# Vector part of the normalised edge rows scaled by ScalarE, tile by tile, in the first stage of a two-layer equivariant graph network

**Trace summary.** The page is one execution under the profiler, slowest core; times in us unless marked ns, Lnnn a source line. Parts: engine busy times, 40 slices in busy tenths (PEclk is TensorE's granted clock), DMA queues, the critical chain, the costliest instruction groups (busy, mean ns, idle before and its releaser), DMA issues. The chain is left out here.

```text
span 2464.0 us, 52479 instructions
## 1 busy us (share of the span) xinstructions
PE 2195.7 (89%) x12620; PEld 1549.5 (63%) x12620; DVE 2033.2 (83%) x6014; ACT 1393.1 (57%) x3163; POOL 1802.7 (73%) x1974
## 2 busy tenths in 40 slices
PE   0899999999999999999995499999969999999993
PEld 0566666666666666666663389999846666666662
DVE  1799999999989999988974688888638888888883
ACT  0666666666666666656652277777624444444442
POOL 2788878888888788887871177777736878888884
PEclk9999999999999999989987799999979999999996
DMA  5566666666666666655662377777645656666661
GB/s 172 164 202 186 196 186 186 184 198 186 195 186 187 186 196 184 197 168 181 190 158 66 88 226 241 246 248 251 211 132 165 180 176 181 186 184 192 190 196 36
DMA packets 277221, 448.54 MB, mean 182 GB/s; under 512 B 92514, under 2 KB 108456, under 8 KB 276946
## 3 DMA queue, kind: packets, MB, share of 16 engines
q1 hardware_dynamic: 199474, 309.42, 41.7%
q0 software_dynamic: 48896, 73.00, 11.9%
q10 hardware_dynamic: 28800, 65.55, 7.0%
HBM read 290.60 MB, written 171.76 MB: 188 GB/s over the span
## 5 line engine op out<-in xcount | busy, mean ns | idle before, releaser
L554 POOL DMA_INDIRECT xg<-in_x,sidx x208 | 219.6, 1056 | 113.5 <-issue 60.8
L1168 POOL DMA_INDIRECT x<-x1d,tidx x200 | 242.5, 1212 | 72.5 <-issue 72.5
L554 POOL DMA_INDIRECT xg<-in_x,didx x208 | 232.3, 1117 | 70.2 <-issue 70.2
L1511 POOL DMA_INDIRECT out_rows<-od,tidx x200 | 223.8, 1119 | 57.1 <-issue 56.8
L1498 POOL DMA_INDIRECT xg<-x,sidx x200 | 208.4, 1042 | 64.9 <-issue 60.1
L620 PE MATMUL banks<-rad,w_sb 64*96 64x512 f32 (+1 forms) x500 | 169.5, 638 | 56.4 <-DVE p_s L836 36.2
L766 ACT ACTIVATE x1n<-xn,shift,r 128x160 f32<-128x160 f32 x400 | 175.2, 512 | 38.9 <-ACT outn L798 32.7
L798 ACT ACTIVATE outn<-un,shift,r 128x160 f32<-128x160 f32 x400 | 174.7, 513 | 7.6 <-POOL shift L594 7.6
L1640 ACT ACTIVATE agg<-banks 128x192 f32<-128x192 f32 x200 | 66.0, 330 | 199.7 <-PE banks L1590 199.7
L697 PE MATMUL banks<-w_sb,Ts 128*128 128x96 f32 x800 | 158.3, 280 | 3.6 <-ACT Tv L781 1.4
L687 PEld LDWEIGHTS banks<-id_sb,x1n 128*128 128x128 f32 (+1 forms) x800 | 92.6, 135 | 105.6 <-issue 105.5
(11 more groups left out here) (237 smaller groups left out, 7015.1 us busy)
## 6 DMA issues: line engine op xcount, KB each, us to landing
ybc<-edge_rows SPq DMA_DIRECT2D x250, 192.0 KB
xn<-in_x SPq DMA_DIRECT2D x100, 320.0 KB, 4.6
x<-x1n ACTq DMA_DIRECT2D x100, 320.0 KB, 4.8
out_rows<-outn ACTq DMA_DIRECT2D x100, 320.0 KB, 2.4
ybc<-edge_rows SPq DMA_DIRECT2D x100, 256.0 KB
dline<-dst_line SPq DMA_DIRECT2D x100, 256.0 KB
self_rows<-selfo SPq DMA_DIRECT2D x50, 384.0 KB
selfo<-self_rows SPq DMA_DIRECT2D x50, 384.0 KB, 5.5
```

The source lines that it names most:

```text
L554: pool.indirect_dma_start(out=xg[u][:, side * TG + t, :], out_offset=None, in_=x, in_offset=bass.IndirectOffsetOnAxis(ap=idx[:, t:t + 1], ...
L1168: pool.indirect_dma_start(out=x1, in_=x1d[u][:, t, :], in_offset=None, out_offset=bass.IndirectOffsetOnAxis(ap=tidx[u][:, t:t + 1], axis=0 ...
L1511: pool.indirect_dma_start(out=out, in_=od[u][:, t, :], in_offset=None, out_offset=bass.IndirectOffsetOnAxis(ap=tidx[u][:, t:t + 1], axis=0 ...
```

**Old kernel.**

- time, median of 3 runs: 2462.7 us (2457.66 to 2468.79)
- profiled execution: its own time, and its span: 2465.8 us, 2464.0 us
- TensorE matmul busy over the span: 2195.7 us, 89%
- VectorE busy: 2033.2 us, 83%
- GpSimd busy: 1802.7 us, 73%
- ScalarE busy: 1393.1 us, 57%
- mean granted TensorE clock: 0.962 of full speed

**Task.**

```python
def _equiv_layernorm(s, v, gamma_s, beta_s, gamma_v):
    mu = jnp.mean(s, axis=-1, keepdims=True)
    var = jnp.var(s, axis=-1, keepdims=True)
    s_n = (s - mu) * jax.lax.rsqrt(var + EPS) * gamma_s + beta_s
    rms = jnp.sqrt(jnp.mean(jnp.sum(v * v, axis=-1), axis=-1, keepdims=True) + EPS)
    v_n = v / rms[..., None] * gamma_v[None, :, None]
    return (s_n, v_n)
...
s_n, v_n = _equiv_layernorm(s, v, gamma_s, beta_s, gamma_v)
src, dst = (edge_index[0], edge_index[1])
msg_s = (s_n @ Ws_src)[src] + (s_n @ Ws_dst)[dst]
msg_v = jnp.einsum('ncx,cd->ndx', v_n, Wv_src)[src] + jnp.einsum('ncx,cd->ndx', v_n, Wv_dst)[dst]
```

**Patch.** The multiplication of the vector part of `z` leaves VectorE's `norm_end`. ScalarE does it in a new `scale_z`, with one activation for each side and tile (eight of 96 columns for each group of edges), placed in its list between `node_turned(MESSAGE, 1)` and `scale_out(ATTEND, 1)`. A new semaphore `zv_ready` tells TensorE's transposes, the gather of source rows and the root of the buffer's next use that it is done.

```diff
--- before.py
+++ after.py
@@ -399,7 +399,7 @@
 
         with ExitStack() as ctx:
             sem = sem_in(ctx)
-            stages = ["sums_ok", "xc_ok", "sq_ok", "ssq_ok", "rstd_ok", "z_ready", "zT_s", "zT_vs", "zT_vd", "zs_sb", "zvs_sb",
+            stages = ["sums_ok", "xc_ok", "sq_ok", "ssq_ok", "rstd_ok", "z_ready", "zv_ready", "zT_s", "zT_vs", "zT_vd", "zs_sb", "zvs_sb",
                       "zvd_sb", "msgs_ps", "msgv_ps", "msgs_sb", "msgv_sb", "w_s", "w_vs", "w_next", "w_prev", "w_vv0", "p_s",
                       "p_vs", "p_next", "p_prev", "p_vv0", "av_ps", "av_sb", "lv_sb", "sig_sb", "svy_ps", "valv_ps", "gate_ps",
                       "gate_sb", "a_sb", "svy_sb", "valv_sum", "valv_sb", "ms_sb", "prod_sb", "h_ps", "hs_sb", "uy_sb",
@@ -557,11 +557,13 @@
 
                     def root(i, u):
                         pool.wait_ge(s0["ssq_ok"], new(i, u))
+                        wait_old(pool, s0["zv_ready"], i, u)
                         pool.tensor_tensor(rstd[u][:].rearrange("p k n -> p (k n)"), ssq[u][:].rearrange("p k n -> p (k n)"), half[:],
                                            ALU.pow).then_inc(s0["rstd_ok"], 1)
 
                     def gather_src(i, u):
                         pool.wait_ge(s0["z_ready"], new(i, u))
+                        pool.wait_ge(s0["zv_ready"], new(i, u))
                         gather(i + 1, u, (0,))
 
                     def gather_dst(i, u):
@@ -622,6 +624,7 @@
 
                     def transpose(i, u):
                         pe.wait_ge(s0["z_ready"], new(i, u))
+                        pe.wait_ge(s0["zv_ready"], new(i, u))
                         wait_old(pe, s0["hs_sb"], i, u)
                         wait_old(pe, s0["hv_sb"], i, u)
                         for bank, c, n, done in ((0, 0, 128, "zT_s"), (1, 128, 96, "zT_vs"), (2, 224, 96, "zT_vd")):
@@ -731,6 +734,16 @@
                         nc.scalar.activation(sq_s[:, :, :, 0:CS], z[u][:, :, 0:2 * CS].rearrange("p t (s c) -> p t s c", s=2), ACT.Square, scale=CS ** -0.5)
                         nc.scalar.activation(sq_v[:, :, 0:CV3], xg[u][:, :, CS:D], ACT.Square, scale=CV ** -0.5).then_inc(s0["sq_ok"], 1)
 
+                    def scale_z(i, u):
+                        act.wait_ge(s0["rstd_ok"], new(i, u))
+                        wait_old(act, s0["zT_vd"], i, u)
+                        for side in range(2):
+                            for t in range(TG):
+                                n, c = side * TG + t, 2 * CS + side * CV3
+                                last = nc.scalar.activation(z[u][:, t, c:c + CV3], xg[u][:, n, CS:D], ACT.Identity,
+                                                            scale=rstd[u][:, 1, n:n + 1])
+                        last.then_inc(s0["zv_ready"], 1)
+
                     def turned(i, u):
                         evict(i, u, "zT_s", "msgs_ps", zs, 0, 128, "zs_sb")
                         evict(i, u, "zT_vs", "msgv_ps", zvs, 1, 96, "zvs_sb")
@@ -813,6 +826,7 @@
                         node(MESSAGE, store_x1, 1)
                         at(ATTEND, gates_out)
                         node(MESSAGE, node_turned, 1)
+                        at(NORM, scale_z)
                         node(ATTEND, scale_out, 1)
                         node(NORM, scale_x1, 0)
                         node(NORM, store_x1, 0)
@@ -861,14 +875,9 @@
 
                     def norm_end(i, u):
                         dve.wait_ge(s0["rstd_ok"], new(i, u))
-                        sides = "p t (s c) -> p s t c"
                         zs_rows = z[u][:, :, 0:2 * CS].rearrange("p t (s c) -> p t s c", s=2)
                         v.tensor_tensor(zs_rows, zs_rows,
                                         rstd[u][:, 0, :].rearrange("p (t s) -> p t s", s=2).unsqueeze(3).broadcast_to([P, TG, 2, CS]),
-                                        ALU.mult)
-                        v.tensor_tensor(z[u][:, :, 2 * CS:2 * D].rearrange(sides, s=2),
-                                        xg[u][:, :, CS:D].rearrange("p (s t) c -> p s t c", s=2),
-                                        rstd[u][:, 1, :].rearrange("p (s t) -> p s t", s=2).unsqueeze(3).broadcast_to([P, 2, TG, CV3]),
                                         ALU.mult).then_inc(s0["z_ready"], 1)
 
                     def products(i, u):
```

**After the run.** Run time went up by 4.4%.

| | before | with the change |
|---|---|---|
| median | 2465.74 us | 2579.14 us |
| ratio (95% interval) | | 1.0444 (1.0388 to 1.05) |
| profiled span | 2464.0 us | 2575.3 us |
| mean granted TensorE clock | 0.962 | 0.94 |

The change makes the kernel 4.4% slower, 113 us in the median. First the busy times of the engines from the page of the changed kernel.

A forecast was written before the change was run, and what follows sets the result against it. It took the order in which engines hand work to each other, with little slack, to bound a turn; each turn grows about 1.85 us, fifty give 93 us, 2462.7 + 93 = 2555 us, range 2505 to 2598 us.

The forecast's parts named there:

- VectorE loses 0.86 us per turn: First stage, VectorE: removing one operation of 0.945 us, which overlaps its neighbour, takes about 0.86 us off its order each turn.
- strongest way to the other side: First stage: the delay finds slack, no loop closes, 0.86 us comes off each turn, 2420 us; faster by over 0.5%: 8%.
- Eight activations at 0.33 us, 2.6 us per turn: First stage, ScalarE: eight added activations of 96 columns cost 0.28 to 0.44 us each, taken as 0.33, 2.6 us per turn.
- ScalarE has room on average, but its list is fixed and outn, x1n and feats move: First stage, ScalarE: busy 600 of 900 us, but the scalings follow GpSimd's root, so the three later results move 3.4 us.
- The loop through GpSimd, ScalarE and VectorE closes: First stage: late feats delay VectorE's statistics to 632.7, GpSimd's next roots from 630.91 to 632.75, and so the next scalings.
- Each turn grows by 1.85 us, fifty by 93 us: First stage: the delay through three engines lengthens each turn by about 1.85 us, 93 us over fifty turns.
- Nothing for the clock: First stage, TensorE: the forecast's sum held no term for a change of the granted clock.
- loop term: First stage: the part of the forecast for longer turns, about 1.85 us each, 93 us over fifty turns.

**Where the prediction was right, and where it missed.**

The main cause of the measured slowdown, 113 us in the median, is a place in a list: the eight scalings stand in ScalarE's fixed list directly behind GpSimd's root and ahead of the activations that the node sum needs, and so close a loop GpSimd, ScalarE, VectorE, GpSimd that is longer than the turn was. With the same scalings moved behind feats the kernel took 2441.93 us, 0.7% less than the kernel before; nothing else was changed. The loss has two parts. The loop makes each turn longer, and its delay opens a gap on TensorE, after which TensorE's clock falls to half. With one more product in that gap the first stage's 49 turns took 1271.5 us, against 1205.8 in the kernel before and 1327.3 in the changed one. So 66 us come with the loop (and with the added product), and the other 56 us with the clock; each of the three figures is from one profile.

Point by point:

- *VectorE loses 0.86 us per turn.* That much work goes, but it was not the turn's bound. With VectorE's scaling left out and nothing in its place the kernel took 2432.78 us, 28 us less than the kernel before in the median (5 to 45 by the interval), and a turn was 0.4 us shorter at most. The prediction's strongest way to the other side, no loop, 0.86 us off each turn and 2420 us, counted 43 us.
- *Eight activations at 0.33 us, 2.6 us per turn.* Mis-sized: from the first scaling at 263.67 to outn at 265.81 are 2.14 us, 0.27 each, just below the stated 0.28 to 0.44, and 0.46 us less per turn than the 2.6 counted. The bounds came from activations with two operand columns and with none; from first start to last end the eight take 2.23 us, 0.28 each, as much as the bare 192-column form by the same measure (0.55 us for two).
- *ScalarE has room on average, but its list is fixed and outn, x1n and feats move.* Right. The first scaling begins 0.04 us after GpSimd's root ends, and outn (the scaled node rows) begins behind the eight, not ahead of the root's end as before. ScalarE is busy for 67% of the stretch from 200 to 1100 us and still sets the turn. The Trainium skill, "TensorE: Matmul & The Clock Gate", section "Architectural detail: the array is 16× 32×32, not 1× 128×128", calls ScalarE and VectorE strict FIFO. The trace agrees: ScalarE idles 0.87 us ahead of the scalings, and outn, whose shift GpSimd computes ahead of the root, starts behind them.
- *The loop through GpSimd, ScalarE and VectorE closes.* Right, and seen in idle times: in an undisturbed turn VectorE waits 1.48 us for feats (the gates that ScalarE computes for the node sum), and GpSimd 2.72 us for VectorE. When VectorE's scaling was put back beside ScalarE's the kernel took 2587.6 us, 1.0523 of the kernel before against 1.0444, with overlapping intervals; undisturbed turns took the same 26.1 and 25.5 us, and VectorE's wait for feats fell from 101.2 to 65.5 us.
- *Each turn grows by 1.85 us, fifty by 93 us.* The step that failed. A turn at full clock grew by 1.25 us, from 24.55 to 25.8; 0.46 us of the difference is the price of the activations. The way from the root to the step in which GpSimd reads VectorE's statistics grew by 1.65 us, and GpSimd's way from there to the next root, which the prediction left as it was, became 0.35 us shorter; why was not tested. (The prediction's 632.7 for the end of VectorE's statistics is a slip: 629.4 and the 3.14 us that lie between the same two points in the kernel before make 632.5. Its next figure, 632.75, is the sum with 0.2 us for the hand-over.) Over 49 turns 1.25 us is 61 us, near the 66 us of the run with the gap filled.
- *Nothing for the clock.* The term that is missing from the sum. VectorE's product p_s stands in its list behind the first node sum, and TensorE waited 1.1 to 1.9 us for it in undisturbed turns of the changed kernel, against 0.4 to 0.9 in those of the kernel before. After nine of these waits the granted clock fell from 1.00 to 0.50 for 18 to 20 us, and turns of 28 to 30 us followed instead of 25.8. One more product of 512 columns in that gap left two falls of 6 us and brought the kernel from 1.0444 to 1.0211 of the time before, some 57 us.

The time fell well inside the range, 24 us above the forecast, in part by luck: a loop term too large by some 30 us and a missing term of 56 us partly cancelled.

The Trainium skill, "TensorE: Matmul & The Clock Gate", section "What's actually happening", states that a clock gate in front of the engine passes half or all of the pulses, by how busy the engine has been recently, and names two states, 1.2 and 2.4 GHz. The trace agrees with the two levels: stretches of 2 us show a granted clock of 1.00, or 0.50 to 0.51, and values between only where a stretch spans a change. Its section "HAM oscillation — how this bites in real kernels" describes a loop whose waits for DMA bring the clock down again in every round. The trace agrees that waits which return bring it down again and again, here in nine of the 49 turns, behind waits of 1.8 to 1.9 us for VectorE: the stretch from 200 to 1100 us has a mean clock of 0.92 with the waits, and of 1.00 with the gap filled.

Open: why only some of the waits of 1.8 to 1.9 us bring the clock down (the one that ends at 263.13 us did not, the one at 366.38 did), and why the kernel before lost it after one of its three waits of 2.17 us; and why the turn behind a fall still takes 29 us at full clock. No run was made on any of these. What bounds the turn at 24.4 us once VectorE is relieved was not tested either; TensorE, busy 96%, is the nearest.

**What to carry to other kernels.**

In a pipeline of engines with fixed lists, an engine with a third of its time free is no free place for work: ask which of the engine's later results has a reader that will wait, and put the new work behind that result, if its own reader is a whole turn away. Here, with VectorE's operation gone, the kernel was 4.4% slower with the eight activations in one place and 0.7% faster with them in another. A delay that opens a gap on TensorE has to be priced twice, once as time and once as clock; and where an added product in the gap makes the kernel faster, the clock was part of the loss. Before moving work off an engine, time the kernel with that work left out: a turn got 0.4 us shorter here, not by the 0.86 us that the work took.

**What the runs showed of the hardware.**

- Adding work to TensorE made the kernel faster: one more product of 512 columns in each of 50 turns took it from 2579.14 to 2514.01 us (from 1.0444 to 1.0211 of the kernel before, each against its own timing of it), since the clock fell to half twice, for 6 us each, instead of ten times, nine of them for 18 to 20 us.
- In the turn from 364 us, with the clock at half for some 18 us, TensorE was busy for 28.07 of 30 us; the turn after it, at full clock, still took 29 us, where undisturbed turns took 25.8. So this fall cost between 7 and 8 us over two turns.
- A wait of about the same length did not always bring the clock down: waits of 2.17 us ended at 399.36, 744.51 and 1089.82 us in the kernel before, and only the last was followed by a fall.
- Eight activations of 128 x 96 with a scale column follow each other every 0.27 us, while one alone is shown with 0.36 us: they overlap. Their number times the mean duration (2.9 us) overstates what they take from the list (2.14 us).
